# Moving a row of negated maxima by one transpose and a transfer, and reordering the last batch's residual sum

### Which function is being tuned?

```python
x = layernorm(x + attn(x))          # 16 heads, random-feature attention
x = layernorm(x + xattn(x, ctx))    # 16 heads, 375 keys, keys = values = ctx
x = layernorm(x + ffn(x))           # 8 experts, the best 2 of each token

def xattn(queries, keys, values, mask):
    energy = einsum('nhqd,nkhd->nhqk', q, k)
    energy = where(mask == 0, -inf, energy)
    attn = softmax(energy / sqrt(256))
    return einsum('nhqk,nkhd->nqhd', attn, v) @ fc_w.T + fc_b
```

### Which lines change?

All sixteen heads' negated maxima are turned by one [112, 16] transpose. ScalarE copies the [16, 112] result to a new tile nmt, and a transfer from ScalarE's queue puts its 16 rows behind one another in row 96 of the packed queries. Units 0 and 1 wait for that transfer. In MAIN, A.output is put ahead of B.unit0; in TAIL, A.output is put ahead of C.table, and the last expert's weight split (W) goes from ahead of B.unit0 to behind A.apply.

```diff
 MAIN:
-    ... A.read B.shift A.normalize T.output A.turn B.unit0
-    B.unit1 A.output B.unit2 B.unit3 ...
+    ... A.read B.shift A.normalize T.output A.turn A.output
+    B.unit0 B.unit1 B.unit2 B.unit3 ...
 TAIL:
-    ... C.rank C.place C.table A.output W B.unit0 B.unit1 B.unit2 B.unit3 B.values0
-    B.values1 B.unit4 B.unit5 A.apply B.unit6 A.pack ...
+    ... C.rank C.place A.output C.table B.unit0 B.unit1 B.unit2 B.unit3 B.values0
+    B.values1 B.unit4 B.unit5 A.apply W B.unit6 A.pack ...

+        nmt = sb("nmt", [H, T], F16)
...
+        nmrow_in = Landing(nc, ctx, "nmrow_in")
...
 def b_max(h):                       # TensorE
     if h < 2 and b < B - 1:
-        pe.wait_ge(nmrow_ready.sem, nmrow_ready.back(b))
+        pe.wait_ge(nmt_ready.sem, nmt_ready.back(b))
...
 def b_shift(b, p):                  # TensorE
     pe.wait_ge(nm_ready.sem, nm_ready.at(b))
-    for n in range(2):
-        dst = max_banks(b)[n][:, 0:8 * T // 2].bitcast(F16)
-        for h in range(8):
-            mm = nc.tensor.transpose(dst[96:97, h * T:(h + 1) * T], nm[:, 8 * n + h:8 * n + h + 1],
-                                     idh[0:T, 0:T], tile_position=(0, 96))
-        mm.then_inc(nmt_mm.sem, 1)
+    dst = max_banks(b)[0][:, 0:T // 2].bitcast(F16)
+    nc.tensor.transpose(dst[0:H, 0:T], nm[:], idh[0:T, 0:T]).then_inc(nmt_mm.sem, 1)
...
 def b_unit(u):                      # TensorE
     if u < 2:
-        pe.wait_ge(nmrow_ready.sem, nmrow_ready.at(b))
+        pe.wait_ge(nmrow_in.sem[p], nmrow_in.at(b, p))
...
 def b_shift(b, p):                  # ScalarE
-    for n in range(2):
-        act.wait_ge(nmt_mm.sem, nmt_mm.at(b, n + 1))
-        src = max_banks(b)[n][:, 0:8 * T // 2].bitcast(F16)
-        nc.scalar.copy(qp[96:97, p, 4 * n:4 * n + 4].rearrange("p g h t -> p (g h t)"),
-                       src[96:97, 0:8 * T]).then_inc(nmrow_ready.sem, 1)
+    act.wait_ge(nmt_mm.sem, nmt_mm.at(b))
+    if b:
+        act.wait_ge(nmrow_in.sem[1 - p], nmrow_in.at(b - 1, 1 - p))
+    src = max_banks(b)[0][:, 0:T // 2].bitcast(F16)
+    nc.scalar.copy(nmt[:], src[0:H, 0:T]).then_inc(nmt_ready.sem, 1)
+    act.wait_ge(nmt_ready.sem, nmt_ready.at(b))
+    act.dma_start(qp[96:97, p].rearrange("p g h t -> p (g h t)"), nmt[:]).then_inc(nmrow_in.sem[p], 16)
```

More of the change, by code:

```diff
@@ L78 @@
     B.max4 C.rank B.max5 B.max6 C.place A.v B.max7 B.max8 W A.low A.k_features B.max9 B.max10 A.q_features B.max11
-    B.max12 T.normalize B.max13 A.kv B.max14 T.turn B.max15 A.read B.shift A.normalize T.output A.turn B.unit0
-    B.unit1 A.output B.unit2 B.unit3 T.apply B.values0 B.unit4 B.unit5 B.values1 B.unit6 A.apply B.unit7 T.turn_x
+    B.max12 T.normalize B.max13 A.kv B.max14 T.turn B.max15 A.read B.shift A.normalize T.output A.turn A.output
+    B.unit0 B.unit1 B.unit2 B.unit3 T.apply B.values0 B.unit4 B.unit5 B.values1 B.unit6 A.apply B.unit7 T.turn_x
     B.values2 B.unit8 B.unit9 A.pack B.unit10 T.logits B.unit11 C.route1 C.route2 B.gather A.high
@@ L87 @@
     T.turn_x A.read B.max14 B.max15 T.logits A.normalize C.route1 C.route2 A.turn C.scatter B.shift C.route3
-    C.route4 C.route5 C.route6 C.route7 C.rank C.place C.table A.output W B.unit0 B.unit1 B.unit2 B.unit3 B.values0
-    B.values1 B.unit4 B.unit5 A.apply B.unit6 A.pack B.values2 B.unit7 S.turn_x B.values3 B.unit8 B.unit9 S.turn_x
+    C.route4 C.route5 C.route6 C.route7 C.rank C.place A.output C.table B.unit0 B.unit1 B.unit2 B.unit3 B.values0
+    B.values1 B.unit4 B.unit5 A.apply W B.unit6 A.pack B.values2 B.unit7 S.turn_x B.values3 B.unit8 B.unit9 S.turn_x
     S.up B.unit10 S.turn_x B.unit11 S.up S.turn B.gather B.max0 B.max1 B.values4 B.values5 S.turn_x S.turn S.down
@@ L96 @@
     C.route2 C.route3 B.unit5 B.unit6 C.route4 C.route5 S.turn_x S.up S.down S.turn S.turn_x S.up B.unit7 S.turn
[L97 to L103, removed]
+    S.down S.up S.down S.turn B.values2 B.values3 S.turn_x B.unit8 B.unit9 S.down S.turn S.up B.unit10 B.unit11
+    S.turn S.down B.values4 B.values5 S.down V U U V U U U B.gather H H U C.route6 T.normalize V V C.route7 S.gather
+    U U H T.turn S.gather D G U T.output H V G S.combine U T.apply V D S.finish S.gather U U U U H T.turn_x D G H U
+    D S.combine G T.logits C.route1 V C.route2 U S.gather H G H C.route3 V C.route4 D S.finish G D S.combine U U U
+    C.route5 D V U U D G S.gather C.route6 H U H S.finish U U V G D H C.route7 U U V S.combine G G V V D H G U H
+    S.finish S.gather U V D G S.combine G V U U H D H G V U U G H S.finish G S.combine D D G D D S.finish G
 """
@@ L334, in build @@
         max_mm, max_ready = count("max_mm", H), count("max_ready", H)
-        nm_ready, nmt_mm, nmrow_ready = count("nm_ready"), count("nmt_mm", 2), count("nmrow_ready", 2)
+        nm_ready, nmt_mm, nmt_ready = count("nm_ready"), count("nmt_mm"), count("nmt_ready")
         s_mm, p_ready, pv_mm = count("s_mm", QUADS * NC), count("p_ready", QUADS * NC), count("pv_mm", QUADS * NC)
@@ L731, in s_up @@
                 if j < 2:
-                    pe.wait_ge(nmrow_ready.sem, nmrow_ready.at(B - 2, j + 1))
+                    pe.wait_ge(nmt_ready.sem, nmt_ready.at(B - 2))
                 else:
```

### Where does the old version spend its time?

The page is one execution under the profiler, slowest core; times in us unless marked ns, Lnnn a source line. Parts: engine busy times, 40 slices in busy tenths (PEclk is TensorE's granted clock), DMA queues, the critical chain, the costliest instruction groups (busy, mean ns, idle before and its releaser), DMA issues.

```text
span 321.1 us, 8430 instructions
## 1 busy us (share of the span) xinstructions
PE 284.7 (89%) x2991; PEld 204.0 (64%) x2991; DVE 218.1 (68%) x582; ACT 179.1 (56%) x388; POOL 118.0 (37%) x167
## 2 busy tenths in 40 slices
PE   8797789999999999989989998499999998988782
PEld 4454466657767767767767765256566766977671
DVE  5504942673795795795795798727888464599985
ACT  1532836567767767767767774645445865431330
POOL 7433242033253253253253685600010000288762
PEclk9999966999999999999999999959999999999998
DMA  7528600089396295198280323210232221123211
GB/s 246 203 66 305 215 13 1 3 240 242 74 306 140 54 311 140 53 303 230 70 231 19 91 79 90 76 51 24 77 100 83 84 68 50 35 59 89 59 44 45
DMA packets 27738, 37.47 MB, mean 117 GB/s; under 512 B 3441, under 2 KB 23345, under 8 KB 27697
## 3 DMA queue, kind: packets, MB, share of 16 engines
q1 hardware_dynamic: 26290, 33.95, 35.7%
q0 software_dynamic: 1152, 2.75, 2.9%
q10 hardware_dynamic: 256, 0.23, 0.3%
HBM read 20.54 MB, written 11.73 MB: 100 GB/s over the span
## 4 chain that ended last, share of the span: by engine, by line
PE 41%; DVE 22%; issue 21%; POOL 10%; ACT 2%; DMA 2%; SPq 1%; POOLq 0%; DVEq 0%; ACTq 0%
DVE mx L1073 7%; PE ppv L629 4%; PE ps L642 4%; PE pa L501 3%; PE pu L606 3%; PE pu L738 3%; DVE wex_l L1305 3%; PE pa L552 2%; PE pa L540 2%; POOL grouped L1406 2%; PE pa L578 2%; PE pu L785 2%; PE pu L615 2%; PE pd L805 2%; DMA values_in<-in_w_v 2%
## 5 line engine op out<-in xcount | busy, mean ns | idle before, releaser
L1073 DVE TENSOR_REDUCE mx<-pu 112x1 f32<-112x375 f32 x112 | 56.6, 540 | 6.9 <-PE pu L606 6.7
L901 ACT ACTIVATE pr<-ps 125x448 f32<-125x448 f32 x96 | 47.5, 543 | 10.0 <-PE ps L642 7.6
L606 PE MATMUL pu<-kp,qp 128*112 128x375 f16 x112 | 33.3, 344 | 7.4 <-DVE mx L1073 5.2
L642 PE MATMUL ps<-qp,kp 128*125 128x224 f16 x192 | 32.3, 279 | 2.3 <-ACT pr L901 1.9
L1346 POOL TENSOR_SCALAR kf<-kf 128x512 f32<-128x512 f32 x16 | 17.5, 1092 | 32.1 <-ACT kf L852 31.4
L642 PEld LDWEIGHTS ps<-qp,kp 128*125 128x125 f16 x192 | 20.9, 142 | 11.3 <-ACT pr L901 6.2
L606 PEld LDWEIGHTS pu<-kp,qp 128*112 128x112 f16 x112 | 13.6, 128 | 21.8 <-DVE mx L1073 15.8
L629 PE MATMUL ppv<-pr,vx 125*17 125x112 f32 x768 | 25.9, 264 | 0.0
L1394 POOL TENSOR_TENSOR hd_l<-hd,hd_h 128x224 f16<-128x224 f32 x16 | 10.3, 655 | 42.2 <-ACT hd_h L944 41.9
L1366 POOL TENSOR_TENSOR kc_l<-kc,kc_h 128x750 f16<-128x750 f32 x8 | 12.5, 1558 | 35.7 <-ACT kc_h L845 35.6
L629 PEld LDWEIGHTS ppv<-pr,vx 125*17 125x17 f32 x768 | 16.2, 97 | 6.7 <-issue 2.4
(11 more groups left out here) (220 smaller groups left out, 719.0 us busy)
## 6 DMA issues: line engine op xcount, KB each, us to landing
grouped<-zero SPq DMA_DIRECT2D x9, 768.0 KB, 9.8
wex<-in_w_experts SPq DMA_DIRECT2D x8, 768.0 KB, 6.7
vx<-in_ctx_rows SPq DMA_DIRECT2D x8, 408.0 KB, 3.3
kc<-in_ctx_cols SPq DMA_DIRECT2D x8, 375.0 KB, 8.6
kp<-kc_h SPq DMA_DIRECT2D x64, 46.9 KB, 3.7
xb<-grouped SPq DMA_DIRECT2D x18, 128.0 KB, 2.1
grouped<-ys SPq DMA_DIRECT2D x18, 128.0 KB, 1.7
x_both_in<-in_x_both SPq DMA_DIRECT2D x8, 240.0 KB, 8.5
```

The source lines that it names most:

```text
L606: nc.tensor.matmul(max_banks(b)[h % 2][0:T, 0:S2], qp[:, p, h // 2, h % 2], kp[:, p, h // 2], start=True, stop=True).then_inc(max_mm.sem, 1)
L642: mm = nc.tensor.matmul(psc[u % 2][0:CH, n * 2 * T:(n + 1) * 2 * T], kp[:, p, 2 * q + n, c * CH:(c + 1) * CH], qp[:, p, 2 * q + n].rearran ...
L901: nc.scalar.activation(pr[:, u % NP], psc[u % 2][0:CH, 0:4 * T], ACT.Exp, scale=1.0 / 16.0).then_inc(p_ready.sem, 1)
L1073: nc.vector.tensor_reduce(mx[:, h:h + 1], max_banks(b)[h % 2][0:T, 0:S2], AX_X, ALU.max).then_inc(max_ready.sem, 1)
```

### How long did it take before?

| | before |
|---|---|
| time, median of 3 runs | 321.3 us (319.68 to 324.59) |
| profiled execution: its own time, its span | 323.05 us, 321.1 us |
| mean granted TensorE clock | 0.971 |
| TensorE matmul busy | 284.7 us (89%) |
| VectorE busy | 218.1 us (68%) |
| ScalarE busy | 179.1 us (56%) |
| GpSimd busy | 118.0 us (37%) |
| chain that ended last, by engine | PE 41%, DVE 22%, issue 21%, POOL 10% |

### What was expected?

The prediction took TensorE, 89% busy, to bound the kernel. Its terms, +2 +0.7 -1 -1.8 -0.5 -0.7 (the clock by its chance), were summed to about -1 us: 320.3 us, range 315.5 to 324.5.

### Did it help?

Change in run time: +6.1%.

The changed kernel takes 341.47 us (median of 4 runs, 339.8 to 341.9) where the kernel before took 322.35 us (4 runs on the same chip): a ratio of 1.0613, with a 95% interval of 1.0525 to 1.0701. It is slower by 6%. Ratios leave out executions more than 1.5% above the fastest of their kernel (here the one of 324.59 us), so they are not the quotients of the medians.

A forecast was written before the change was run, and what follows sets the result against it.

The forecast's parts named there:

- The transfer itself, issued near 147.4, should land near 150, just hidden: In the repeated batches, the transfer of the maxima's row was to land while the output projection runs, 149.52 to 150.64.
- The strongest alternative: Transfer beside key spreads takes their 3.7 us or more, every batch's first unit stalls about a microsecond more: 329 us; slower: 0.08.
- 0.7 us lost: In the second batch no output projection hides the row's transfer, so 0.7 us is lost there.
- Of 1.2 us some 0.5 us stays: Repeated batches: units 0 and 1 behind the projection delay the exponentials; ScalarE's idle time absorbs part; four batches, 2 us lost.
- The path gains only some 0.15 us: Repeated batches: fifteen transposes go, but ScalarE's ao copy still has to end, so the path gains only some 0.15 us.
- the 1.8 us: At the table: earlier residual sum gains 0.5 us, the variance root's undisturbed first step some 1.3 us; 1.8 us won.
- The higher clock: At the table or last batch, TensorE's shorter idle time might keep its clock up: 3 us more, one chance in four.
- The first batch's 1 us: The first batch was to gain about 1 us.
- The last batch's 0.5 us: The last batch was to win 0.5 us.

### Why was the prediction wrong?

The prediction was about 1 us of gain (its terms add up to 1.3), 320.3 us, within 315.5 to 324.5 us; measured were 341.47 us. **The main cause of the loss is that the transfer that puts the negated maxima into row 96 lands late** (there are eight such rows, one for each batch): it took 5.82, 3.59 and 5.97 us in the third to fifth batch, and 6.55 us in the second, because SyncE's queue of loads was still draining through the transfer engines; on idle engines the same transfer took 1.7 us. In these four batches that queue also has zero fills, two or three stores of zeros of 768 KB each. With the fills held back until a row had landed, the time fell from 341.47 to 331.72 us, while the same move did nothing for the kernel before (321.56 us, ratio 0.9998). The second cause is the new order of steps: alone, without the transfer, it made a repeated batch (there are four, the third to the sixth) 25.4 us for 24.1.

- **"The transfer itself, issued near 147.4, should land near 150, just hidden": this step failed.** The step was that the transfer lands 2.6 us behind its issue, while the output projection runs; it took 3.6 to 6.55 us. The prediction took a landing time without looking at what the engines would be doing at that moment. The trace of the kernel before had it: with the batch's transposes at 146.33 us, the transfer engines were full (window, its length, then the busy us of TensorE's matmuls and weight loads, VectorE, ScalarE and GpSimd with their counts, granted clock, DMA share, GB/s; a DMA share of 1.00 or more is all sixteen engines):

```profile
144.00:146.00 2.00, 1.98 (x42) 1.65 (x40) 1.69 (x4) 0.89 (x3) 0.94 (x2) 1.00 1.08 384
146.00:148.00 2.00, 2.00 (x30) 1.70 (x27) 0.35 (x3) 1.54 (x3) 0.00 (x0) 1.00 1.06 383
```

- **The clock's part in the price of a late row was left out as well.** TensorE waited, and came back at half its clock. The same view of the changed kernel around its third row, which was issued at 104.94 us:

```profile
108.30:110.80 2.50, 0.00 (x0) 0.00 (x0) 1.71 (x5) 0.00 (x0) 1.09 (x3) 1.00 0.05 10
110.80:113.00 2.20, 1.93 (x12) 1.17 (x15) 0.45 (x2) 1.34 (x3) 0.67 (x1) 0.54 0.00 0
113.00:117.00 4.00, 4.00 (x46) 2.68 (x47) 0.00 (x0) 2.26 (x6) 0.00 (x0) 0.50 0.00 2
```

  It did nothing for 2.5 us, and then the granted clock was 0.54 and 0.50, near and at the 1.2 GHz level, until about 117 us. This batch took 30.16 us, and 25.17 us where the fills were held back: 5.0 us, of which the idle wait is half. The Trainium skill, page "TensorE: Matmul & The Clock Gate", section "HAM oscillation — how this bites in real kernels", describes work that starts at the lower clock after each wait for a transfer; the trace agrees, with 0.50 from 113 to 117 us. Not every wait had that price: with the transfer and the old order of steps, TensorE waited 2.55 us for its third row as well, the clock stayed at 1.00 behind the wait, and the batch took 26.4 us.

- **The strongest alternative was near the mechanism and too small.** It had the transfer run beside the key spreads (the copies of 46.9 KB that lay out the keys, behind the loads in SyncE's queue) and take their 3.7 us or more: a microsecond more in every batch, and 329 us. What ran beside the third row were indeed mostly spreads. But the spreads alone don't do it: the changed kernel's seventh row was issued at 219.28 us amid them and landed in 1.8 us. It takes the bulk ahead of them, which makes the spreads late too, and it costs up to 5 us in a batch. Whether a row is held up by the bulk itself or by the spreads queued behind it was not told apart: with the fills held back, the spreads had gone as well when the third row was issued.

- **The second batch, "0.7 us lost", was 6.75 us**, for the same reason: there the units stand right behind the transposes, with no projection to run meanwhile. With the fills held back it was still 3.4 us: the row took 3.85 us, as 2.35 MB of other loads and spreads share its stretch.

- **"Of 1.2 us some 0.5 us stays" was a mis-sized term.** It was the price of running the output projection ahead of the first two units, which used to fill its wait: 2 us in four batches. The exponentials did begin 1.3 us later behind the transposes (4.33 us after their start for 3.03), but 1.07 us of it stayed, 4.3 us in four batches: 25.17 us for a repeated batch whose row landed in time, for 24.10. From the first exponential to the end of the query packing ScalarE's run shrank only from 7.08 to 6.85 us; in the rows of both kernels its idle time there ends on TensorE's units, so it was no slack that could absorb a later start.

- **"The path gains only some 0.15 us" from the transposes held:** the output projection starts 2.99 us behind the transpose for 3.19 us.

- **At the table of blocks the 1.8 us were not won.** The self-attention's output step, with its residual sum, was moved ahead of the table step, and the weight split behind it, so that GpSimd's variance root would start earlier and run undisturbed. The first step of the variance's root did fall from 1.60 us to 0.19 us, and the normalized tokens came 1.2 us earlier against the start of the projection (6.30 us for 7.51). But the moved weight split now stands on VectorE ahead of its part of the query packing, which had to wait for the split's end. The timeline there, after the change:

```profile
224.99 0.19 POOL L1338 TENSOR_SCALAR rsa<-mva 128x1 f32<-128x1 f32 x1
...
227.98 1.76 DVE L1304 SCALAR_TENSOR_TENSOR wex_l<-wex,wex_h 128x1536 f16<-128x1536 f32 x1 [0.67 <-ACT wex_h L976]
...
229.66 0.80 DVE L1065 TENSOR_SCALAR qp<-pa,small_in 128x448 f16<-128x448 f16 x2
```

  The packing's transposes began at 228.12 us, and VectorE took theirs up 1.54 us later, where it had taken 0.41 us before: 1.1 of the 1.2 us were given back. Against the projection's start, VectorE's part of the packing begins 9.50 us later, for 9.59 before. The projection itself ran at the lower clock here (2.02 us for four matmuls instead of 1.10), so this counts the change's gain low. From the sixth row's batch to the end the kernel won 0.8 us in all, less than the 1.8 us by which the kernel before differs there from itself with its fills held back (162.7 and 161.0 us). The higher clock, to which the prediction gave one chance in four and 3 us, did not come: the clock was 0.50 from 220.2 to 223.4 us and 0.69 from 231.4 to 235.4 us, where the kernel before had 0.50 from 211 to 215 us.

- **The two small terms stay open.** The first batch's 1 us came as 0.7, with the same clock of 0.78 from 46 to 62 us in both profiled executions; but two profiled executions of the old transposes differ there by 2.7 us (at clocks of 0.78 and 1.00), so 0.7 us proves little. The last batch's 0.5 us was not taken apart.

### What carries over to other kernels?

Before a value on the critical path goes by a transfer, read the share of busy transfer engines at the moment of its issue, not a transfer's median: 16 rows of 224 bytes took 1.7 us on idle engines and up to 6.5 us behind a few megabytes of bulk loads. If it must be a transfer, hold back what is not urgent (here the zero fills) until it has landed; that took no time from the kernel before and gave the changed one 10 us. And a step moved out of a gap has to find another one: reread the order of each engine for what now stands behind it.

### What did the runs show of the hardware that was not expected?

The row's transfer went out on ScalarE's queue and still waited for SyncE's. It was not its start that came late: the third row of the changed kernel was issued at 104.94 us and its first packets ran 1.2 us later, and on idle engines the sixth row, issued at 190.55 us, took as long to its first packets. (Only the second row, issued at 72.30 us among loads at 407 GB/s, had none before 75.0 us.) But all 32 packets of the sixth row ran from 191.7 to 191.9 us, and those of the third were spread over some 3.5 us. Here are the packets of both queues (q1 is SyncE's, q10 ScalarE's) from 106 to 107, from 107 to 108 and from 109 to 110 us, with MB and share of 16 engines:

```profile
q1 hardware_dynamic: 229, 0.14, 70.1%
q10 hardware_dynamic: 20, 0.00, 1.9%
...
q1 hardware_dynamic: 147, 0.09, 48.7%
...
q10 hardware_dynamic: 10, 0.00, 1.5%
...
q1 hardware_dynamic: 27, 0.02, 6.3%
q10 hardware_dynamic: 2, 0.00, 0.2%
```

Thirty of the row's 32 packets had run by 108 us, and the last two ran after 109.5 us, in a stretch in which all sixteen engines together were 6% busy. That is as much as one engine's share, so it looks as if a single engine with a longer queue held up the whole row; the rows do not name the engine. With the fills held back, all 32 ran within one window of 0.9 us (104.0 to 104.9 us). The Trainium skill, page "DMA: Bandwidth & Descriptors", section "Queues, rings and completion order", says that SyncE's and ScalarE's queues use a ring each on the same 16 engines, and that an engine takes turns between the queues by packets; that the two queues share their engines agrees with this trace, where the row took 5.82 us. What in an engine held its packet up, the turns, the writes under way or the memory behind them, no run here tells apart.
